# Self projections paired over two groups, own weights split at the group's end, self outputs quantised earlier, feed-forward transposes in their own banks

**Profile.** One profiled execution on the slowest core, in us unless ns is written; L12 is line 12 of the kernel. 1 busy time (PEld: TensorE's weight loads), 2 busy tenths in 40 slices (PEclk: granted clock), 3 DMA queues, 4 the chain that ended last, 5 costly groups with the idle time before them and its releaser, 6 DMA issues. The chain is left out here.

```text
span 427.0 us, 6864 instructions; the slowest of 8 cores (424.8 to 428.0 us)
## 1 busy us (share of the span) xinstructions
PE 374.8 (88%) x2572; PEld 344.0 (81%) x2572; DVE 286.6 (67%) x586; ACT 251.2 (59%) x449; POOL 228.9 (54%) x225
## 2 busy tenths in 40 slices
PE   1998899999877788799999999999999999979482
PEld 1988788997776687699899899899899899968241
DVE  2166759778667966859669679679678674752454
ACT  3526364473218365778588588588788786763122
POOL 1444839495415446597657567567467435633030
PEclk9999999999899899999999999999999999999576
DMA  7740650701005032007007006010510310010000
GB/s 214 219 161 10 200 190 26 222 2 49 2 2 150 1 100 98 2 9 239 1 12 236 0 29 218 2 51 1 196 51 2 124 51 2 0 51 0 0 0 12
DMA packets 7375, 31.32 MB, mean 73 GB/s; under 512 B 2096, under 2 KB 2224, under 8 KB 5040
## 3 DMA queue, kind: packets, MB, share of 16 engines
q1 hardware_dynamic: 7344, 30.91, 22.9%
HBM read 30.77 MB, written 0.13 MB: 72 GB/s over the span
## 5 line engine op out<-in xcount | busy, mean ns | idle before, releaser
L139 PE MATMUL b_slot<-wb_hi,ctx_features_hi 128*128 128x256 f32 (+1 forms) x208 | 62.3, 299 | 1.0 <-PEq L156 1.0
L140 PE MATMUL b_slot<-wb_lo,ctx_features_hi 128*128 128x256 f32 (+1 forms) x208 | 58.9, 283 | 0.0
L141 PE MATMUL b_slot<-wb_hi,ctx_features_lo 128*128 128x256 f32 (+1 forms) x208 | 58.5, 281 | 0.0
L1527 PE MATMUL b_slot<-pT,vx 128*128 128x256 f32 (+1 forms) x208 | 50.2, 380 | 0.0
L738 POOL TENSOR_TENSOR wb_lo<-wb_raw,wb_hi 128x512 fp32r<-128x512 f32 (+1 forms) x16 | 39.4, 2465 | 18.2 <-ACT wb_hi L732 17.3
L1527 PEld LDWEIGHTS b_slot<-pT,vx 128*128 128x128 f32 (+1 forms) x208 | 38.4, 191 | 3.9
L1242 DVE TENSOR_REDUCE mxp<-b_slot 128x1 f32<-128x800 f32 (+1 forms) x32 | 31.0, 986 | 15.1 <-PE b_slot L141 15.0
L139 PEld LDWEIGHTS b_slot<-wb_hi,ctx_features_hi 128*128 128x128 f32 (+1 forms) x208 | 38.7, 186 | 1.5 <-issue 1.2
L1045 ACT ACTIVATE probs_cross<-b_slot,mxx 128x800 f32<-128x800 f32 (+1 forms) x32 | 29.4, 926 | 17.9 <-DVE mxx L1246 17.5
L140 PEld LDWEIGHTS b_slot<-wb_lo,ctx_features_hi 128*128 128x128 f32 (+1 forms) x208 | 38.6, 186 | 0.6
L141 PEld LDWEIGHTS b_slot<-wb_hi,ctx_features_lo 128*128 128x128 f32 (+1 forms) x208 | 38.7, 186 | 0.0
(11 more groups left out here) (306 smaller groups left out, 1170.6 us busy)
## 6 DMA issues: line engine op xcount, KB each, us to landing
wb_raw<-dram_w_group SPq DMA_DIRECT2D x8, 1024.0 KB, 10.2
vg_raw<-dram_abc_vg SPq DMA_DIRECT2D x4, 1024.0 KB, 6.8
wp_raw<-dram_w_proj SPq DMA_DIRECT2D x8, 512.0 KB, 4.2
sqk_raw<-dram_abc_sqk SPq DMA_DIRECT2D x3, 768.0 KB, 4.5
wo_raw<-dram_abc_wo SPq DMA_DIRECT2D x4, 512.0 KB, 3.3
ff_raw<-dram_w_gate SPq DMA_DIRECT2D x2, 1024.0 KB, 7.3
ff_raw<-dram_w_up SPq DMA_DIRECT2D x2, 1024.0 KB, 8.0
ff_raw<-dram_w_down SPq DMA_DIRECT2D x2, 1024.0 KB, 7.3
```

What stands on the lines that cost most here:

```text
L139: pe.matmul(out, lh, rh, start=first, stop=False, **kw)
L140: pe.matmul(out, lh, rl, start=False, stop=False, **kw)
L141: return pe.matmul(out, ll, rh, start=False, stop=last, **kw)
L1527: last = pe.matmul(at("OX", g)[:, 0, 0:2 * P], vx[g % 2][0:r, t], pT[m % 2][0:r, i], start=t == 0, stop=t == CT - 1)
```

**Timings so far.**

| | before |
|---|---|
| device time, median of 3 runs (lowest to highest) | 429.6 us (429.45 to 440.46) |
| the profiled execution's own time | 429.99 us |
| its span as the page has it; core 0, whose trace is read below | 427.0 us; 428.0 us |
| TensorE matmul busy, weight load busy | 374.8 us (88%), 344.0 us (81%) |
| VectorE, ScalarE, GpSimd busy | 286.6 us (67%), 251.2 us (59%), 228.9 us (54%) |
| mean granted TensorE clock, core 0 | 0.964 |

**Computes.**

```python
xq = fp8(clip(x / in_scale))                       # one rounding each for q, qx, k, v
q, qx, k, v = (xq * in_scale) @ W.T * w_scale      # self queries, cross queries, self keys, self values
kx, vx = split(cond @ w_kv_x.T)                    # cross keys and values, not quantised
q, qx, k, kx = (layernorm(z) for z in (q, qx, k, kx))
out = concat(softmax(q @ k.T) @ v, softmax(qx @ kx.T) @ vx)
x = x + fp8(out * smooth / scale) @ wproj.T        # then layernorm
h = int8(fwht(x)); u = silu(h @ gate.T) * (h @ up.T)
x = layernorm(x + int8(fwht(u)) @ down.T)          # ternary gate, up, down
```

**Patch.** The key weights of two neighbouring groups, or the value weights, now lie side by side: an even group projects the self keys of itself and the next group, an odd group the self values, each in matmuls of 256 columns. The value weights of group 0 come in a load of their own and are split on GpSimd at the start. Copies of the projected rows, `qk_raw` and `v_self`, have two buffers. In groups 1 to 6 ScalarE's `self_out` and VectorE's rounding of it come ahead of the copies and the statistics of the next inputs; the split of the own weights moves behind the queries' split; GpSimd finishes the query rows ahead of the cross keys' roots. In the feed-forward each of the four transposes has a bank of its own, and TensorE gets extra matmuls of the identity whose results nobody reads.

```diff
-H_Q, H_QX, H_K, H_V, H_KX, H_VX = 0, 2, 4, 5, 6, 7
+H_Q, H_QX, H_KV, H_KX, H_VX = 0, 2, 4, 6, 7
+def fill_array(pe, ident, out, n):
+    for _ in range(n):
+        pe.matmul(out, ident[:], ident[:], start=True, stop=True)
...
# GpSimd
+            def first_value_weights():
+                pool.wait_ge(s["consts_in"], 16 * 7)
+                for kd in range(KD):
+                    last = pool.tensor_scalar(v0_raw[:, kd], v0_raw[:, kd], wb["head_scale"][:, kd, 3:4], 1.0, ALU.mult, ALU.mult)
...
             x_roots(0, 1)
+            first_value_weights()
             x_roots(1, 0)
...
                 if f + 1 < GROUPS:
                     scale_group(pool, wb, f + 1)
-                if g and f + 1 < GROUPS:
-                    low_group(pool, wb, f + 1, "own")
...
                     qk_roots(f)
                     qk_centred(f)
+                    qk_normed(f)
                     x_roots(f, 0)
-                    qk_normed(f)
                     x_roots(f, 1)
...
                     low_group(pool, wb, f + 1, "ctx")
+                if g and f + 1 < GROUPS:
+                    pool.wait_ge(s["qk_lo"], f + 1)
+                    low_group(pool, wb, f + 1, "own")
# ScalarE
                 cross_exp(g, 1)
+                if project:
+                    self_out(g)
                 if more:
                     inputs_copied(f)
...
-                elif f + 1 < GROUPS:
-                    high_group(act, wb, f + 1, "own")
-                self_out(g)
+                if not project:
+                    self_out(g)
...
                     x_turned(f, 0)
                     qk_turned(f)
+                    if f + 1 < GROUPS:
+                        high_group(act, wb, f + 1, "own")
                     x_turned(f, 1)
# VectorE
                     row_sums(g)
+                if project:
+                    self_halfway(g)
                 if more:
                     inputs_stats(f)
...
-                sl.wait_out(dve, "OS", g)
-                round_fp8_halfway(dve, ys[:], es[:], s["rounded_s"], 5 * g)
+                if not project:
+                    self_halfway(g)
# TensorE, inputs(f)
-                for j, h in ((0, H_K), (1, H_V)):
-                    for t in range(TT):
-                        for kd in range(KD):
-                            m = exact(pe, ps[:, 1, (2 * t + j) * P:(2 * t + j + 1) * P], xq_all[:, j, kd, t * P:(t + 1) * P],
-                                      head_cols(kd, h, 1), kd == 0, kd == KD - 1)
+                for t in range(TT):
+                    for kd in range(KD):
+                        m = exact(pe, ps[:, 1, 2 * t * P:2 * (t + 1) * P], xq_all[:, f % 2, kd, t * P:(t + 1) * P], head_cols(kd, H_KV, 2), kd == 0, kd == KD - 1)
# TensorE, the last group's output projection: 6 fills ahead of the cross half
+                        if g == GROUPS - 1:
+                            fill_array(pe, ident, at("T", g, 1)[:, 0, 0:P], 6)
# feed-forward
-        ... [(("UT", i), 3 + i % 2) for i in range(QUARTERS)]
+        ... [(("UT", i), (3, 4, 0, 1)[i]) for i in range(QUARTERS)]
             sl.filled(m, "H1")
+            fill_array(pe, ident, at("V")[:, 0, 0:P], 9)
...
             gate_and_up(3)
+            fill_array(pe, ident, at("V")[:, 0, 0:P], 4)
             mixed_turned(0)
+            fill_array(pe, ident, at("V")[:, 0, 0:P], 1)
+            mixed_turned(1)
+            fill_array(pe, ident, at("V")[:, 0, 0:P], 3)
+            mixed_turned(2)
+            rotated(0)
+            mixed_turned(3)
             for i in range(1, QUARTERS):
-                mixed_turned(i)
-                rotated(i - 1)
-            rotated(QUARTERS - 1)
+                rotated(i)
+            fill_array(pe, ident, at("GU", 0)[:, 0, 0:P], 12)
```

More of the change, by code:

```diff
@@ L35 @@
 QUANT = ("q", "qx", "k", "v")
-KIND_HEADS = ((H_Q, HPG), (H_QX, HPG), (H_K, 1), (H_V, 1))
+KIND_HEADS = ((H_Q, HPG), (H_QX, HPG))
 FP8_MAX = 448.0
@@ L708, in scale_group @@
     for kd in range(KD):
-        for j, (h, n) in enumerate(KIND_HEADS):
+        for j, h, n in (*((j, h, n) for j, (h, n) in enumerate(KIND_HEADS)), (2 + g % 2, H_KV, 2)):
             heads = wb["raw"][g % 2][:, kd, h:h + n]
@@ L751, in attention_two @@
         xq_own, xq_all = sb("xq_own", [P, 2, KD, P], F32R), sb("xq_all", [P, 2, KD, T], F32R)
+        v0_raw, v0 = sb("v0_raw", [P, KD, P]), pair("v0", [P, KD, P])
         wp_raw, wp = sb("wp_raw", [P, 4, D]), pair("wp", [P, 4, D])
-        qk_raw, qk_self, q_full, q = sb("qk_raw", [P, 6, P]), sb("qk_self", [P, 4 * P]), sb("q_full", [P, 2 * P]), pair("q", [P, 2 * P])
-        vs = sb("v_self", [P, TT, P])
+        qk_raw, qk_self, q_full, q = sb("qk_raw", [P, 2, 6, P]), sb("qk_self", [P, 4 * P]), sb("q_full", [P, 2 * P]), pair("q", [P, 2 * P])
+        vs = sb("v_self", [P, 2, TT, P])
         kx_raw, kx_sq = sb("kx_raw", [P, CT, P]), [sb(f"kx_sq{i}", [P, UNIT, P]) for i in range(2)]
@@ L789, in attention_two @@
                  "rounded_s rounded_x rounded_v part_ready own_ready hT_ready y_ready rounded ff_in ff_abs ff_inv ff_wide "
-                 "ff_done had_in had_copied first_qk")
+                 "ff_done had_in had_copied first_qk v0_step")
         s = {n: sem("b_" + n) for n in names.split()}
@@ L865, in _ @@
         def _(sp):
+            sp.dma_start(v0_raw[:], dram["w_first_value"]).then_inc(s["consts_in"], 16)
             sp.dma_start(own[:], dram["own_tile"]).then_inc(s["own_in"], 16)
@@ L899, in qk_centred @@
             def qk_centred(f):
-                pool.tensor_tensor(qk_raw[:], qk_raw[:], qk_mv[:, :, 0].unsqueeze(2).broadcast_to([P, 6, P]), ALU.subtract).then_inc(s["qk_centred"], 1)
+                rows = qk_raw[:, f % 2]
+                pool.tensor_tensor(rows, rows, qk_mv[:, :, 0].unsqueeze(2).broadcast_to([P, 6, P]), ALU.subtract).then_inc(s["qk_centred"], 1)
             def qk_normed(f):
@@ L904, in qk_normed @@
                 pool.wait_ge(s["qk_centred"], f)
-                pool.tensor_tensor(qk_raw[:], qk_raw[:], qk_rstd[:].unsqueeze(2).broadcast_to([P, 6, P]), ALU.mult).then_inc(s["qk_normed"], 1)
+                rows = qk_raw[:, f % 2]
+                pool.tensor_tensor(rows, rows, qk_rstd[:].unsqueeze(2).broadcast_to([P, 6, P]), ALU.mult).then_inc(s["qk_normed"], 1)
+            def first_value_weights():
+                pool.wait_ge(s["consts_in"], 16 * 7)
+                for kd in range(KD):
+                    last = pool.tensor_scalar(v0_raw[:, kd], v0_raw[:, kd], wb["head_scale"][:, kd, 3:4], 1.0, ALU.mult, ALU.mult)
+                last.then_inc(s["v0_step"], 1)
+                pool.wait_ge(s["v0_step"], 1)
+                pool.tensor_copy(flat(v0[0]), flat(v0_raw)).then_inc(s["v0_step"], 1)
+                pool.wait_ge(s["v0_step"], 2)
+                pool.tensor_tensor(flat(v0[1]), flat(v0_raw), flat(v0[0]).bitcast(F32), ALU.subtract).then_inc(s["v0_step"], 1)
             def x_roots(f, i):
@@ L1007, in first_values_copied @@
                 sl.wait_full(act, "V", 0)
-                sl.release(act.activation(vs[:], at("V", 0)[:, 0, 0:TT * P].rearrange("p (t d) -> p t d", t=TT), ACT.Copy), "V", 0)
+                sl.release(act.activation(vs[:, 0], at("V", 0)[:, 0, 0:TT * P].rearrange("p (t d) -> p t d", t=TT), ACT.Copy), "V", 0)
             def inputs_copied(f):
@@ L1012, in inputs_copied @@
                 ps = at("P", f)
[L1013 to L1017, removed]
+                pair_of = ps[:, 1].rearrange("p (t j d) -> p j t d", t=TT, j=2)
+                last = act.activation(qk_raw[:, f % 2, 0:4].rearrange("p h d -> p (h d)"), ps[:, 0], ACT.Copy)
+                if f % 2:
+                    last.then_inc(s["qk_copied"], 1)
+                    sl.wait_full(act, "OS", f - 1)
+                    for j in range(2):
+                        last = act.activation(vs[:, (f + j) % 2], pair_of[:, j], ACT.Copy)
+                    sl.release(last, "P", f)
+                else:
+                    act.activation(qk_raw[:, 0, 4:6], pair_of[:, 0], ACT.Copy).then_inc(s["qk_copied"], 1)
+                    sl.release(act.activation(qk_raw[:, 1, 4:6], pair_of[:, 1], ACT.Copy), "P", f)
             def qk_turned(f):
@@ L1191, in first_inputs @@
             def first_inputs():
-                heads = [at("P", 0)[:, 0, n * P:(n + 1) * P] for n in range(4)] + [at("P", 0)[:, 1, n * P:(n + 1) * P] for n in range(2)]
+                heads = [at("P", 0)[:, 0, n * P:(n + 1) * P] for n in range(4)] + [at("P", 0)[:, 1, 2 * n * P:(2 * n + 1) * P] for n in range(TT)]
                 dve.wait_ge(s["first_qk"], 1)
@@ L1210, in first_inputs_normed @@
                 for n in range(6):
-                    last = dve.tensor_scalar(qk_raw[:, n], heads[n], qk_mv[:, n, 0:1], qk_rstd[:, n:n + 1], ALU.subtract, ALU.mult)
-                sl.release(last, "P", 0)
+                    dve.tensor_scalar(qk_raw[:, 0, n], heads[n], qk_mv[:, n, 0:1], qk_rstd[:, n:n + 1], ALU.subtract, ALU.mult)
```

(57 more changed lines are left out.)

**After the run.** The kernel now needs 2.7% less time.

The changed kernel takes 417.31 us (median of 4 runs, 416.71 to 419.29) against 429.7 us before (429.45 to 440.46): a ratio of 0.9728 with a 95% interval of 0.97 to 0.9755, so 12.4 us less. The 440.46 us is an execution in a slower state of the chip, and the ratio and its interval leave such executions out. The profiled execution of the changed kernel took 417.26 us. The two lines of the page that were shown of before, now of the changed kernel: TensorE's busy share and its granted clock, in 40 slices of 415.5 us. The clock of the last three slices, 0.5, 0.7 and 0.6 before, is now at 0.9, 0.9 and 0.8.

A forecast was written before the change was run, and what follows sets the result against it. The prediction took TensorE to bound groups 1 to 6, its one regular wait being for the normalised cross keys. It summed 5.6 + 5 - 2 + 3 - 0.5, about 11 us, to 418.5 us, between 413 and 424.

The forecast's parts named there:

- What leaves TensorE's list shortens each group: Groups 1 to 6, TensorE as bound: pairing key and value matmuls saves 0.8 us a group in seven groups, 5.6 us.
- The wait for the normalised cross keys: Mid-group: with the own weights' split gone, TensorE's 0.86 us wait ends, about 0.9 us in six groups, 5 us.
- The two terms: In the groups: 5.6 us from paired key and value matmuls, 5 us from ending TensorE's wait for the cross keys.
- The loss taken off for the split's new place, 2 us: Right before the next scores: ScalarE and GpSimd now split there, costing 0.3 us a group, 2 us.
- The slow multiply: VectorE's multiply for the cross keys: runs beside GpSimd, takes 2.41 us; without the mid-group split it ends ahead of TensorE.
- The feed-forward, 3 us forecast: Rotations, 5.9 us first to last start: own banks remove waits between quarters, fills keep some of the clock; 3 us.
- The first value weights, 0.5 us forecast: At the start: the first value weights on GpSimd may cost 0.5 us.
- The other side: Moved split stretches VectorE's query split and keys' second half, holds next scores 2.5 us in six groups: 434 us; slower 0.04.

**Why the prediction was right in its time and wrong in steps.**

**The main cause of the measured outcome.** The kernel went from 429.7 to 417.3 us mainly because the split of the own weights, 3.5 us on GpSimd, left the middle of the group. With that split alone put back, the changed kernel took 425.6 us: 8.2 of the 12.4 us were gone. This move is also what lets the pairing of the key and value matmuls count: it was worth 1.0 us in the groups in the old order and 5.1 in the new one. Between group 0's row sums and group 7's, before took 210.9 us and the changed kernel 201.3 on cores whose clock did not dip. Most of the rest is the feed-forward, 28.9 to 25.1 us, and some of it was paid back at the start of attention two.

**"What leaves TensorE's list shortens each group": this step failed.** The prediction took TensorE as the bound of the groups and gave the pairing of key and value matmuls 5.6 us on its own account, 0.8 us in each of seven groups. The size was read rightly: eight paired matmuls take 0.95 us where sixteen took 1.74. But with the pairing alone the kernel took 430.1 us, no gain at all, and the groups fell by 1.0 us. A busy share of 88%, and of 97% in the steady groups, hid that a chain beside TensorE set the period. The chain runs from ScalarE's copies of the projected rows over the split on GpSimd, the self rounding and the query rows behind it, and the root, to VectorE's multiply of the cross keys. It does not hang on the projections: in a group of core 4 before, their last matmul ended at 223.9 us, and the copies began at 224.29, right behind ScalarE's exponentials of the cross scores. So TensorE, faster by 0.8 us, only met a wait sooner: 0.6 us a group for a bank, and the old 0.86 us for the keys. Once the split was out of the way the same pairing was worth 5.1 us (206.4 to 201.3), about 0.85 us in six of the seven intervals between row sums; the first, of 23 us, did not shrink. TensorE was then busy without a gap in the steady groups, and only there was it the bound that the prediction had assumed.

**The wait for the normalised cross keys.** That taking the split away would end this wait was right. With the new order of split, self outputs and query rows alone, and the projections unpaired, the groups fell by 4.5 us (210.9 to 206.4) and the wait was gone. It had stood in five groups and not in six, since the last projecting group has no split to make; 0.9 us in five groups is 4.5. The two terms were added as if each stood alone. The order was the condition of the other: 4.5 alone, 1.0 for the pairing alone, 9.6 together.

**The loss taken off for the split's new place, 2 us: mis-sized.** Nothing of it shows: 0 us against 2. The prediction feared that the split would be in the way right before the next scores. The new order alone gained the whole wait, and in a group of core 4 GpSimd finishes the split 1.6 us ahead of its next work. The self outputs, which moved as well, bring nothing measurable: with them put back the kernel took 417.7 us, with 0.2 us of slack left in the group looked at, where the changed kernel has 1.4 us.

**The slow multiply.** The prediction blamed the overlap with GpSimd for part of the wait. The trace bears out the overlap: the same multiply of 1,024 elements takes 2.41 us beside GpSimd's pass over the query rows and 1.23 us without. The Trainium skill, "GPSIMD Engine Reference", section "Specifications", says that GpSimd's SBUF interfaces are shared with VectorE's and contended by instructions with two SBUF inputs; the trace agrees, 2.41 against 1.23 us. But with the split back and the multiply fast, TensorE still waited 1.70 us, so the slow multiply was a part of the old wait at most. What the prediction did not count is that the split held VectorE as well as GpSimd: VectorE's step on six numbers of the query rows' statistics, ahead of the self rounding, took 2.67 us beside the split and 0.17 us without it, and GpSimd then sat idle for 0.76 us until the rounding was done. In the run with the split put back the rounding stood ahead of that step, GpSimd had no such gap, and the keys were late all the same: the split and the queue behind it were the cause.

**The feed-forward, 3 us forecast, 3.8 measured, for a partly wrong reason.** It gave own banks and fills a share each without dividing them. Compared between cores whose clock rose at a like moment, banks and order are worth about 0.5 us; they were not tried alone. The fills hold the granted clock at 1.00, which is 2.4 GHz, up to the end of the rotations; without them it stood at 0.57, mostly the lower level of 1.2 GHz, through some ten microseconds ahead of the rotations on core 0. Without the fills alone the kernel took 421.5 us, and the feed-forward 27.2 us in the mean in place of 25.1. The remaining 1.2 us of the 3.8 is a clock that came up sooner on seven of eight cores even without fills; why stays open. What the fills bring was also not where the prediction had it, in the rotations: without the fills those of core 0 still ran at full clock, 0.23 us a matmul, and the time was lost ahead of them and behind. The Trainium skill, "TensorE: Matmul & The Clock Gate", section "What's actually happening", says that the throttled clock is the default state and that activity releases it; the trace agrees, with a clock of 1.00 with the fills and 0.57 without over the same 12 us of core 0, most of them the first part of the feed-forward.

**The first value weights, 0.5 us forecast, 1.6 us measured.** All kernels with the new start took 48.0 to 48.8 us there in the mean, against 46.9. On the two cores of the changed kernel whose clock dipped only once, early and briefly, it was 46.9 and 47.0, about 0.5 us more than the 46.4 of the same cores before, which is the forecast. On the other six the clock dipped a second time or later, as it had on one core of eight before; this is the term that was mis-sized. Two windows of core 6 of the kernel before (limits, us, busy time and count of TensorE's matmuls, its weight loads, VectorE, ScalarE and GpSimd, granted clock, DMA share, GB/s) show a granted clock that is back at 1.00 in the second:

```profile
140.00:150.00 10.00, 7.81 (x56) 7.63 (x56) 9.28 (x31) 3.26 (x5) 3.96 (x3) 0.86 0.00 1
150.00:160.00 10.00, 8.52 (x67) 8.18 (x67) 6.65 (x13) 6.43 (x14) 5.13 (x2) 1.00 0.30 105
```

The same windows of core 6 of the changed kernel, with 0.84 in both:

```profile
140.00:150.00 10.00, 7.33 (x51) 7.16 (x50) 9.14 (x31) 3.18 (x5) 6.05 (x7) 0.84 0.00 1
150.00:160.00 10.00, 8.88 (x64) 8.62 (x63) 5.13 (x12) 6.24 (x15) 3.33 (x2) 0.84 0.29 105
```

Ahead of the dip VectorE makes one copy more, and on this core TensorE's wait for the cross keys grows from 2.2 to 2.7 us. Whether this tips the clock was not tried, so that stays open.

**The other side**, a slower kernel because the moved split would stretch VectorE's query split and hold the next scores, did not come: VectorE's part of the query split took 0.28 and 0.43 us as before, its split of the second half of the keys 0.76 us as before although it now runs beside GpSimd's split, and the period of a steady group fell from 31.6 to 29.8 us.

So the time was met, 417.3 against 418.5 us, in part by luck. The sum reached it over terms that do not stand alone, and its misses cancel: the feared 2 us did not come, the pairing and the wait gave about 0.5 us less each, the feed-forward gave 0.8 us more, and the start cost 1.1 us more. The groups gave 9.6 us on the cores whose clock did not dip and 8.9 in the mean of all, where 8.6 were forecast.

**What to carry to other kernels.**

An engine that is 88% busy over the span, or 97% in the stage that counts, is the bound only if its waits are gone: one wait of under a microsecond that comes back in every period, at the end of a chain through other engines, can swallow whatever is taken off the busy engine. Follow that chain back to where it starts, take out of it what does not belong there (here a split that is needed only a group later), and cut the busy engine's work after that. For two edits of which one lifts the bound of the other, time each alone and both together before giving either a price.

**What the runs showed of the hardware.**

- A matmul of 128 columns on operands of four bytes starts every 0.11 us and one of 256 columns every 0.12 us, so half the columns saved next to nothing. The weight loads of these matmuls start at the same pace.
- The granted clock differs between the cores of one execution of one program: at the start of attention two, on six cores of the changed kernel it fell for some microseconds in a stretch where two kept 1.00, and those six took about 2 us longer there (48.7 to 49.3 against 46.9 to 47.0 us).
- Idle matmuls whose result nobody reads paid for themselves on a stage that waits on other engines: without them the feed-forward took 27.2 us in the mean of the cores, with them 25.1, and the kernel 421.5 against 417.3.
- Beside a GpSimd pass two VectorE steps took longer than their own time: on core 4 a step on six numbers took 2.67 us beside the 3.5 us split, ending with it, and 0.17 us without it, and the multiply of 1,024 elements 2.41 us in place of 1.23.
